# Attention: a group's outputs in one burst of eight key blocks in place of two bursts of four

## The edit

In TensorE's sequence the four key blocks of the first burst move behind six half-tile transposes and two score tiles, to stand directly ahead of the other four. No other engine's sequence is touched, and no instruction is added or removed.

```diff
@@ -1516,7 +1516,6 @@
                         scores(h, t - 7)
                         scores(h, t - 6)
                     turn(h, h3, t - 13, 0)
-                    outputs(h, g - 3, range(0, NKT // 2))
                     turn(h, h3, t - 13, 1)
                     turn(h, h3, t - 12, 0)
                     turn(h, h3, t - 12, 1)
@@ -1527,7 +1526,7 @@
                         scores(h, t - 4)
                     turn(h, h3, t - 11, 1)
                     turn(h, h3, t - 10, 0)
-                    outputs(h, g - 3, range(NKT // 2, NKT))
+                    outputs(h, g - 3, range(NKT))
                     if late:
                         scores(h, t - 3)
                     turn(h, h3, t - 10, 1)
```

## The program it belongs to

```python
attn = jnp.einsum('bhqd,bhkd->bhqk', q, k)
attn = attn + position_bias
attn = attn / SCALE
attn = jax.nn.softmax(attn, axis=-1)
y = jnp.einsum('bhqk,bhkd->bhqd', attn, v)
y = y.transpose(0, 2, 1, 3).reshape(B, Tq, C)
return y @ W_proj
```

## Where the time went without the edit

| | before |
|---|---|
| median time | 2046.63 us (2 runs, 2046.49 to 2046.78) |
| profiled execution: time, span | 2045.69 us, 2043.9 us |
| busy in the span: PE, DVE, ACT, POOL | 98%, 77%, 62%, 53% |
| chain that ended last, by engine | PE 89%, DVE 5%, others 2% or less each |
| transposes (L1483), outputs (L1501), scores (L1395) in that chain | 22%, 12%, 12% |
| outputs run from, to (start) | 311.4 us, 1251.1 us |
| granted TensorE clock, mean | 0.996 |

### Profiler output for the unedited kernel

One profiled execution on the slowest core, in us unless ns is written; L12 is line 12 of the kernel. 1 busy time (PEld: TensorE's weight loads), 2 busy tenths in 40 slices (PEclk: granted clock), 3 DMA queues, 4 the chain that ended last, 5 costly groups with the idle time before them and its releaser, 6 DMA issues.

```text
span 2043.9 us, 37475 instructions
## 1 busy us (share of the span) xinstructions
PE 2005.0 (98%) x13956; PEld 1598.7 (78%) x13956; DVE 1573.0 (77%) x2496; ACT 1271.7 (62%) x2295; POOL 1075.0 (53%) x1034
## 2 busy tenths in 40 slices
PE   9999989999999999999999999889999999999999
PEld 8888877777777777777777777677887887887887
DVE  6444559999999999999999994566767767767773
ACT  3322259999999999999999994343443434443441
POOL 1121237878778787877878785662342324315221
PEclk9999999999999999999999999999999999999999
DMA  8665677655565665556566544962253253234223
GB/s 301 214 229 200 215 237 196 178 139 150 151 173 150 180 182 138 147 155 172 151 176 184 142 100 152 350 209 103 63 174 114 69 180 93 83 118 156 84 72 114
DMA packets 151460, 326.50 MB, mean 160 GB/s; under 512 B 15602, under 2 KB 48370, under 8 KB 149234
## 3 DMA queue, kind: packets, MB, share of 16 engines
q1 hardware_dynamic: 119666, 264.34, 44.6%
q10 hardware_dynamic: 31616, 59.77, 7.9%
HBM read 248.56 MB, written 75.50 MB: 159 GB/s over the span
## 4 chain that ended last, share of the span: by engine, by line
PE 89%; DVE 5%; POOL 2%; DMA 2%; ACT 2%; issue 1%; SPq 0%; DVEq 0%; ACTq 0%; POOLq 0%
PE bank L1483 22%; PE bank L1640 14%; PE bank L1665 12%; PE bank L1380 12%; PE bank L1395 12%; PE bank L1501 12%; PE bank L1560 3%; DVE zop L1174 2%; DVE w_lo L1219 1%; DMA z_raw_first<-z_scr 1%; PE bank L1437 1%; POOL z L632 1%; DMA w_raw<-W 1%; PE bank L1579 0%; DMA xin<-x 0%
## 5 line engine op out<-in xcount | busy, mean ns | idle before, releaser
L1069 DVE CUSTOM_DVE_ANT_0 xs<-bank,bias_sb 128x1024 f32<-128x1024 f32 x512 | 609.8, 1220 | 30.3 <-PE bank L1395 29.8
L707 ACT ACTIVATE xs<-xs,exp_bias 128x1024 f32<-128x1024 f32 x512 | 582.8, 1146 | 13.4 <-DVE exp_bias L1069 13.4
L573 POOL TENSOR_SCALAR xs<-xs,inv_sum 128x1024 f32<-128x1024 f32 x512 | 570.7, 1128 | 25.2
L1483 PEld LDWEIGHTS bank<-ident,xs 128*128 128x128 f32 x4096 | 468.8, 141 | 104.5 <-issue 44.3
L1483 PE MATMUL bank<-ident,xs 128*128 128x128 f32 x4096 | 537.4, 274 | 6.7 <-ACT probsT L671 4.5
L1130 DVE COPY probsT<-bank 128x512 f32<-128x512 f32 x512 | 334.5, 685 | 23.4 <-PE bank L1483 23.4
L1395 PE MATMUL bank<-pack 128*128 128x512 f32 x1024 | 347.6, 430 | 0.1
L671 ACT ACTIVATE probsT<-bank 128x512 f32<-128x512 f32 x512 | 290.5, 595 | 75.5 <-PE bank L1483 66.6
L569 POOL TENSOR_TENSOR inv_sum<-row_sum,minus_one 128x2 f32<-128x2 f32 x256 | 179.1, 700 | 220.8 <-ACT xs L707 220.8
L1501 PE MATMUL bank<-probsT,v_sb 128*32 128x256 f32 x4096 | 247.3, 382 | 0.0
L1501 PEld LDWEIGHTS bank<-probsT,v_sb 128*32 128x32 f32 x4096 | 120.1, 109 | 87.6 <-issue 21.3
(11 more groups left out here) (147 smaller groups left out, 3185.1 us busy)
## 6 DMA issues: line engine op xcount, KB each, us to landing
bias_sb<-bias SPq DMA_DIRECT2D x128, 512.0 KB, 5.6
pack<-q_scr SPq DMA_DIRECT2D x128, 256.0 KB, 5.9
pack<-k_scr SPq DMA_DIRECT2D x128, 256.0 KB, 6.6
w_raw<-W SPq DMA_DIRECT2D x128, 256.0 KB, 2.8
k_scr<-qk_out ACTq DMA_DIRECT2D x32, 512.0 KB, 3.7
q_scr<-qk_out ACTq DMA_DIRECT2D x32, 512.0 KB, 7.6
w_raw<-W1c SPq DMA_DIRECT2D x32, 512.0 KB, 3.7
xin<-x SPq DMA_DIRECT2D x8, 1024.0 KB, 7.6
```

What stands on the lines that cost most here:

```text
L573: pool.tensor_scalar(xs[:, k, :], xs[:, k, :], inv_sum[:, k:k + 1], 0.0, ALU.mult, ALU.add).then_inc(normalised, 1)
L707: act.activation(xs[:, i, :], xs[:, i, :], ACT.Exp, bias=exp_bias[:, i:i + 1], scale=-1.0, accum_out=row_sum[:, i:i + 1]).then_inc(exp_rea ...
L1069: dve.tensor_tensor_reduce(out=xs[:, j % NX, :], in0=scores_bank(j), in1=bias_sb[:, qt, :], scale=-INV_SCALE, scalar=3.4e38, op0=ALU.add, ...
L1483: last = pe.transpose(bank[:, pT_bank(h3, j, half), k * P:(k + 1) * P], xs[:, j % NX, kt * P:(kt + 1) * P], ident[:, :])
```

## On the chip

Slower: a run takes 4.4% more time than it did.

The changed kernel takes 2138.07 us (2 runs, 2137.99 to 2138.16) against 2046.63 us, a ratio of 1.0441 with a 95% interval of 1.0416 to 1.0467: 91.4 us slower, inside the stated range and 7 us above the stated time. The profiled execution has a span of 2136.3 us, 92.4 us more than before.

The account below looks back on a forecast made before the run. It took the loop between nearly full TensorE and VectorE, fixed in order, as the bound: 1.73 - 0.35 = 1.38 us a group, times 62 to 64 groups 86 to 88 us, somewhat less if copies spread better; 2131 us, range 2098 to 2146.

Parts of the forecast that it names:

- the stated range: Whole kernel: predicted time between 2098 and 2146 us; slower by over 2% was given 0.87.
- the stated time: Whole kernel: predicted 2131 us.
- the loss comes from the loop between the engines: Attention stage: VectorE, fixed in order with some 0.64 us to spare, and TensorE lean on each other; 86 to 88 us.
- The size in each group: Scores behind the second burst: 1.73 us longer burst less 0.35 us gained before it, 1.38 us later, with the whole loop.
- One hand-over saved between transposes and outputs: TensorE's bursts: merging them drops one hand-over, saving 0.13 us a group.
- The prediction's case for the other side: Attention stage: buffers let TensorE run ahead, only the saved hand-over counts, 64 x 0.13 = 8 us, time 2038 us.
- VectorE's copy is what TensorE waits for: Third half tile after the first burst: reuses the bank VectorE's copy empties; without the burst TensorE waits, gaining about 0.35 us.
- The rival, that one long burst starves the other engines: Experiments' theory C: the burst of eight itself starves the other engines wherever waits lie; 2138 us with edits; no chance given.
- a better spread of the copies: VectorE's copies in the attention loop: if they spread better, the loss is somewhat less than 86 to 88 us.

## Afterwards

### Why the prediction was right, and where it was incomplete

**The main cause.** The first burst of four outputs stood where TensorE, whose order is fixed, would otherwise wait: the transposes of the tile behind it (t-12, the fifth of a group) need GpSimd to have normalised that tile and VectorE to have emptied a bank. Without the burst TensorE stands idle there for 1.19 us in each group, 1.15 of them ahead of the first of these transposes, and the 1.73 us of outputs are then done later, on the way to the scores that VectorE, ScalarE and GpSimd live on. The period of a group grows from 14.86 to 16.24 us, and 64 groups make 88 of the 91 us. Two kernels with two bursts of four show that the place decides: with the first burst moved behind the last transposes before that wait the kernel took 2047.92 us, as before, and with it moved one half-tile transpose further, behind the wait, 2133.94 us.

**That the loss comes from the loop between the engines, though TensorE was 98% busy and led the chain: right.** TensorE's share of the chain says only that it had work all the time, not that less of it at one place would end sooner. VectorE was busy 14.22 of 14.86 us and in fixed order, so the time that TensorE saved at one place could not be used.

**The size in each group: right in its sum, with two small errors in its terms that cancel.** Predicted: 1.73 us for the longer burst, less 0.35 us by which TensorE gets to it sooner, 1.38 us. Measured: the burst of eight occupies 3.59 us against 1.86 us, 1.73 us more. The held-up transposes started 0.49 us after VectorE's copy had ended (715.83 against 715.34; the prediction took 715.75) and start 0.05 us after it now (719.88 against 719.83): 0.44 us sooner, not 0.35. From there to the burst TensorE takes 2.87 us where it took 2.77, which the prediction had as unchanged. VectorE's run from its first bias behind the burst to the end of that copy is as long as before, 8.85 against 8.86 us. The period grew by 1.38 us.

**One hand-over saved between transposes and outputs: right, and lost in the wait.** Two bursts of four occupy 1.87 and 1.86 us, one of eight 3.59 us, 0.14 us less (0.13 was predicted). The other side of a hand-over was not in that term: before the change a burst began 0.96 us after the start of the eight transposes ahead of it, scores 0.79 us after such a start. The prediction's case for the other side, that buffers let TensorE run ahead and only this saving counts (2038 us), fell with TensorE's 1.19 us of idle time a period. The Trainium skill's page "TensorEngine Tiling (Array Packing)", section Key Properties, says that a change of tiling mode drains the engine. The outputs use 128x32 tiles and the transposes 128x128 ones, so the 0.14 us behind a burst and the 0.17 us ahead of one (0.96 less 0.79) are in line with it, but no run separated this from other causes.

**That VectorE's copy is what TensorE waits for: incomplete.** The prediction named this one wait. There are two loops of nearly the same length: VectorE's biases and copies, and ScalarE's exponentials with GpSimd's normalisations. The wait for GpSimd could be read from the trace of the kernel before, where this row is the normalisation of tile t-12:

```profile
713.52 1.14 POOL L573 TENSOR_SCALAR xs<-xs,inv_sum 128x1024 f32<-128x1024 f32 x1
```

It ends at 714.65 us, and TensorE's transposes of the tile began at 715.39, 0.74 us later. Without the 1.87 us of the burst TensorE would have been there 1.13 us too early, an estimate from these rows; the wait measured 1.15 us. With VectorE's copy put one bias earlier the changed kernel took 2136.7 us, with the normalisation of tile t-12 put earlier 2133.2 us, with both 2122.75 us, where the removal of both waits had been expected to bring some 67 us back. Each edit handed the wait to the next in line: to the third of GpSimd's tiles, to VectorE's copy, to VectorE's next copy. That the sum came out all the same is in part luck: both loops happen to be equally long within some hundredths of a microsecond (periods of 16.24 us, and 16.23 us with the first one cut), and the prediction had looked at one. GpSimd's wait alone can cost as much: with two bursts of four, the first of them behind the first half of tile t-12, TensorE waited 1.15 us for GpSimd and not for VectorE there, and the kernel took 2133.94 us. On the kernel before, the same two edits gave 2046.67 us, nothing. The Trainium skill's page "Perfetto Trace Analysis", in its section Optimization Strategies under Optimizing DMA Performance, advises to optimize those engines that block the critical path while TensorE is idle. Here that paid next to nothing for one engine at a time (the attention ended 1.2 us later with VectorE's copy earlier, and 1.3 us sooner with GpSimd's tile earlier), since another holds TensorE up by as much.

**The rival, that one long burst starves the other engines: not needed for the loss.** Two bursts of four with the first one at the wrong place cost 88.7 us, about what one burst of eight cost. One burst of eight at the first place was not run, so what its length costs by itself is not shown.

**The time, 7 us above the stated one.** The sum in the prediction was 86 to 88 us; the stated time took off a few for a better spread of the copies, which did not come. Of the difference of 92.4 us between the profiled executions 88.9 us have come about when the projection behind the attention starts (at 1331.1 us against 1242.2 us). The other 3.5 us lie behind it, where nothing was changed: in the first 120 us there the mean granted clock of TensorE was 0.94 against 0.96, and behind them 0.99 against 1.00, so more of that time went at the lower of its two levels (1.2 and 2.4 GHz), with TensorE idle a tenth of the 120 us in both (busy 108.80 and 107.20 us). Thirteen executions of the kernel before, which ran beside the experiments, lie between 2044.02 us (clock 0.996) and 2049.84 us (0.993), and in the eight profiled executions told of here the part behind that start took 801.5 to 805.2 us, so an amount like that comes without any change. What makes the clock differ stays open.

### What to carry to other kernels

When several engines are nearly full, independent work of the busiest one is worth most at the place where it would otherwise wait; look for what the other engines do under it before moving it, and read how long each input of the instructions behind it has been ready when they start (here 0.49 us for VectorE's copy and 0.74 us for GpSimd's tile, less than the 1.87 us of the burst). Here a wait that the trace named, once removed, was replaced by the next one in line: follow the second-latest condition as well before expecting its time back.

### What had not been expected

Two waits on different engines, of 1.15 and 0.29 us, could be removed one at a time for next to nothing, and together for some 15 us, out of 91 us. And the whole loss sits on one step of TensorE's order: four transposes, some 0.4 us of work, separate 2047.92 us from 2133.94 us.
